# Reordering the start of an eight-layer kernel: row attention ahead of weight preparation, and a weight split moved one layer earlier

**Trace summary.** The page is one execution under the profiler, slowest core; times in us unless marked ns, Lnnn a source line. Parts: engine busy times, 40 slices in busy tenths (PEclk is TensorE's granted clock), DMA queues, the critical chain, the costliest instruction groups (busy, mean ns, idle before and its releaser), DMA issues.

```text
span 1997.9 us, 34342 instructions
## 1 busy us (share of the span) xinstructions
PE 1755.7 (88%) x12026; PEld 1351.8 (68%) x12026; DVE 933.8 (47%) x2428; ACT 887.6 (44%) x1936; POOL 170.6 (9%) x188
## 2 busy tenths in 40 slices
PE   2699997999878999999998799988999849996998
PEld 1588895666556666666665699974666527774887
DVE  3322224555445555555554332225555345554775
ACT  0234342555426666666665344433455415553222
POOL 0200003111000000000000200020111010002000
PEclk9899999999989999999999799998999969997999
DMA  6000000111010000000020000000110000001000
GB/s 227 0 1 1 0 1 22 44 46 46 26 64 1 4 3 3 3 3 0 3 87 5 20 1 1 0 11 17 32 32 22 19 23 23 22 22 64 1 0 21
DMA packets 30264, 46.08 MB, mean 23 GB/s; under 512 B 5044, under 2 KB 25544, under 8 KB 28504
## 3 DMA queue, kind: packets, MB, share of 16 engines
q1 hardware_dynamic: 30168, 44.78, 7.4%
HBM read 30.73 MB, written 1.05 MB: 16 GB/s over the span
## 4 chain that ended last, share of the span: by engine, by line
PE 65%; ACT 14%; DVE 10%; issue 7%; POOL 1%; DMA 0%; ACTq 0%; DVEq 0%; SPq 0%; POOLq 0%
PE probs_ps L638 14%; ACT shared L2091 6%; PE scores L1319 5%; PE scores L626 5%; PE scores L628 4%; PE scores L627 4%; PE probs_ps L1283 4%; PE probs_ps L1286 4%; PE mixed L1299 4%; ACT attn_work L2114 3%; PE scores L1263 3%; PE scores L1265 3%; DVE shared L2037 2%; PE scores L1923 2%; PE misc L1964 2%
## 5 line engine op out<-in xcount | busy, mean ns | idle before, releaser
L638 PEld LDWEIGHTS probs_ps<-w_down,shared 128*128 128x128 f32 x2560 | 303.4, 194 | 8.3 <-issue 0.4
L638 PE MATMUL probs_ps<-w_down,shared 128*128 128x128 f32 x2560 | 305.3, 278 | 0.0
L1495 DVE TENSOR_REDUCE attn_neg_max<-scores 128x4 f32<-128x1024 f32 (+1 forms) x192 | 216.7, 1132 | 137.1 <-PE scores L1265 98.8
L803 DVE SCALAR_TENSOR_TENSOR x<-probs_ps,comb,x 128x128 f32 (+1 forms) x384 | 108.3, 345 | 324.7 <-PE probs_ps L638 323.7
L907 ACT ACTIVATE shared<-scores,l_small 128x512 f32<-128x512 f32 x256 | 171.9, 690 | 186.4 <-PE scores L628 185.2
L1628 ACT ACTIVATE shared<-probs_ps 128x512 f32<-128x512 f32 (+1 forms) x384 | 195.6, 560 | 112.6 <-PE probs_ps L1286 109.2
L2091 ACT ACTIVATE shared<-scores,wide_neg_max 128x384 f32<-128x384 f32 x256 | 152.1, 594 | 162.4 <-DVE wide_neg_max L2026 138.2
L1286 PE MATMUL probs_ps<-attn_q,attn_k_own 128*128 128x256 f32 (+1 forms) x768 | 194.4, 364 | 0.0
L626 PE MATMUL scores<-attn_q,attn_k_own 128*128 128x512 f32 x384 | 164.5, 428 | 12.8 <-DVE attn_q L704 8.4
L2026 DVE TENSOR_REDUCE wide_neg_max<-scores 128x1 f32<-128x384 f32 x256 | 130.7, 552 | 78.4 <-PE scores L1925 78.4
L628 PE MATMUL scores<-attn_q,attn_k_own 128*128 128x512 f32 x384 | 157.3, 410 | 0.0
(11 more groups left out here) (231 smaller groups left out, 2728.8 us busy)
## 6 DMA issues: line engine op xcount, KB each, us to landing
attn_k_own<-attn_work SPq DMA_DIRECT2D x192, 64.0 KB, 2.0
w_up<-in_l_up SPq DMA_DIRECT2D x6, 1024.0 KB, 8.0
w_down<-in_l_down SPq DMA_DIRECT2D x4, 1024.0 KB, 10.7
attn_work<-in_l_mask SPq DMA_DIRECT2D x8, 512.0 KB, 3.9
attn_ctx<-in_ctx_t SPq DMA_DIRECT2D x24, 128.0 KB, 2.4
attn_w<-in_l_w SPq DMA_DIRECT2D x1, 2048.0 KB
xnt<-in_ctx_t SPq DMA_DIRECT2D x1, 1024.0 KB, 5.2
y<-in_l_memory SPq DMA_DIRECT2D x1, 1024.0 KB
```

The source lines that it names most:

```text
L638: ins = nc.tensor.matmul(k.probs_ps[:, e % 2, t * P:(t + 1) * P], k.shared[:, e % 2, f * CW + t * P:f * CW + (t + 1) * P], k.w_down[:, e, ...
L1495: nc.vector.tensor_reduce(self.m.neg_max[:, qt, :, g], scores, AX.X, ALU.max, negate=True).then_inc(self.scores_drained.sem, 1)
```

**Starting point.**

| what | us |
|---|---|
| median of three runs (1994.39 to 1995.92) | 1994.94 |
| profiled execution, its own time | 1999.83 |
| profiled execution, span of the trace | 1997.9 |
| TensorE busy with matmuls | 1755.7 (88%) |
| VectorE, ScalarE, GpSimd busy | 933.8, 887.6, 170.6 |
| TensorE's share of the chain that ended last | 65% |
| share of that chain: ScalarE's exponentials in the wide attention (L2091) | 6% |
| ScalarE's high half of one expert's weights (L933, 24 of them), each | 0.61 |
| GpSimd's low half of one expert's weights (L963), mean of the first 8 | 1.27 |

**Computes.**

```python
def _L0_xattn_ref(inputs, V, K, Wq, Wk, Wv, Wo):      # the row attention: one query row per batch
    x = jnp.broadcast_to(inputs[:, -1, :][:, None, :], (b, S, E))
    ...                                               # q, k, v in 16 heads of 8
    p = softmax(einsum('bhqd,bhkd->bhqk', q, k))
    return einsum('bhqk,bhkd->bhqd', p, v) ... @ Wo.T

def _L0_ffn_ref(x, Wp, sim_matrix, temperature, W1, b1, W2, b2):   # first expert layer, "cosine"
    gate_scores = l2norm(x @ Wp.T) @ l2norm(sim_matrix).T / temperature
    top_v, top_i = jax.lax.top_k(gate_scores, 2)
    ...                                               # comb: softmax of the two, at their experts
    h = gelu(einsum('bsd,edf->ebsf', x, W1) + b1[:, None, None, :], approximate=False)
    return einsum('ebsd,bse->bsd', einsum('ebsf,efd->ebsd', h, W2) + b2[:, None, None, :], comb)

def _L1_ffn_ref(x, fast_b, w_fc, w_proj, u, v, gate):  # the dense layer; its weights depend on no activation
    def _bitlinear(x, w_latent):
        scale = clip(mean(abs(w_latent), axis=1, keepdims=True), 1e-05, None)
        tern = clip(round(w_latent / scale), -1.0, 1.0)
        return x @ ((w_latent + (tern - w_latent)) * scale).T
    r = maximum(_bitlinear(x, w_fc) + gate * (x @ v.T @ fast_b.T @ u.T), 0.0)
    return _bitlinear(r * r, w_proj)

# L2 attention ("wide"): 16 heads of 64, 256 context tokens and 128 memory slots
# L2 expert layer ("softmax"): relu experts, top 2 of softmax(x @ gate_w.T), 8 experts of 128 x 512
```

**Modification.**

`Setup` is no longer a layer of its own. Its gate part is woven into `RowAttention`, which now leads the list, and its dense part becomes `DenseWeights`, run inside the first expert layer's last chunk. The row attention loads and works in two groups of four batches, the context product is formed with the tokens' weights as the stationary side, and the division by the softmax's sum comes after it. The first expert layer's statistics and first normalisation are issued from the row attention's VectorE program. GpSimd's low halves there wait for the normalised first chunk. In the first chunk of the first two expert layers the gate scores and the bias product are issued later. The second expert layer's weights are loaded and split during the wide attention's first batch.

```diff
 class RowAttention:
     def tensor(self, pe):
...
+        for j in range(2):
+            pe.wait_ge(k.loaded_ctx_t[j], 16)
+            for i in range(self.GB):
+                b = self.GB * j + i
+                ins = nc.tensor.matmul(k.scores[i * Q32:(i + 1) * Q32, j, 0:S], self.qk[:, b * Q32:(b + 1) * Q32],
+                                       self.ctx_t[:, b * S:(b + 1) * S], start=True, stop=True)
+            ins.then_inc(done, 1)
+        self.setup.tensor_unit(pe)
...
+        self.setup.tensor_gate(pe)
+        for j in range(2):
+            pe.wait_ge(k.loaded_ctx_n[j], 16)
+            pe.wait_ge(*self.turned[j](1))
+            for t in range(TPB):
+                for i in range(self.GB):
+                    r = slice(i * Q32, (i + 1) * Q32)
+                    ins = nc.tensor.matmul(self.mix_ps[j][r, :], self.pt[:, j, t, r],
+                                           self.ctx_n[:, TPB * (self.GB * j + i) + t, :], start=(t == 0),
+                                           stop=(t == TPB - 1), skip_group_check=True)
+            ins.then_inc(done, 1)
...
     def vector(self, dve, order):
...
-        dve.wait_ge(k.loaded_row, 32)
+        dve.wait_ge(k.loaded_last, 16)
         k.ln_vector_stats(dve, order, self.x_last, 1, self.stats, 0)
...
+        self.vector_add(dve, 0)
+        dve.wait_ge(*self.added(1))
+        after.vector_stats(dve, order, 0)
+        self.vector_pick(dve, 1)
+        self.vector_add(dve, 1)
+        after.vector_scale(dve, order, 0)
+        self.vector_add(dve, 2)
+        after.vector_xnt(dve, order, 0)
+        self.vector_add(dve, 3)
...
     def sync(self, sp):
...
+        sp.dma_start(self.x_last[:, 0, :], ins["x_last"]).then_inc(k.loaded_last, 16)
+        sp.dma_start(k.consts[:], ins["consts"]).then_inc(k.loaded_consts, 16)
+        sp.dma_start(k.ident[:], ins["ident"]).then_inc(k.loaded_ident, 16)
+        sp.dma_start(self.w[:], ins["row_w"]).then_inc(k.loaded_row, 16)
+        sp.dma_start(self.ctx_t[:, 0:half], ins["ctx_t"][:, 0:half]).then_inc(k.loaded_ctx_t[0], 16)
+        sp.dma_start(self.ctx_n[:, tiles[0], :], ctx_n[:, tiles[0], :]).then_inc(k.loaded_ctx_n[0], 16)
+        sp.dma_start(self.ctx_t[:, half:], ins["ctx_t"][:, half:]).then_inc(k.loaded_ctx_t[1], 16)
+        self.setup.sync(sp)
+        sp.dma_start(k.x[:, tiles[0], :], x[:, tiles[0], :]).then_inc(k.loaded_x[0], 16)
+        sp.dma_start(self.ctx_n[:, tiles[1], :], ctx_n[:, tiles[1], :]).then_inc(k.loaded_ctx_n[1], 16)
+        after = self.after
+        after.load_half(sp, 0)
+        sp.dma_start(k.x[:, tiles[1], :], x[:, tiles[1], :]).then_inc(k.loaded_x[1], 16)
+        after.load_half(sp, 1)
+        sp.dma_start(k.causal_raw, ins["causal"]).then_inc(k.loaded_causal, 16)
+        after.extra.sync(sp)
+class DenseWeights:
+    def tensor(self, pe, e):
+        if e == 4:
+            pe.wait_ge(*self.ternary(1))
+            self.turned(0)
+        if e == 6:
+            pe.wait_ge(*self.drained(1))
+            nc.tensor.matmul(self.ps[0:16, 0:D], self.lora[:, 0:16], self.lora[:, 16:16 + D], start=True, stop=True)\
+                .then_inc(self.full.sem, 1)
+        if e == 7:
+            pe.wait_ge(*self.drained(2))
+            nc.tensor.matmul(self.ps[:], self.lora_m[:], self.lora[:, 16 + D:], start=True, stop=True)\
+                .then_inc(self.full.sem, 1)
+        if e == E:
+            pe.wait_ge(*self.drained(3))
+            pe.wait_ge(*self.ternary(2))
+            self.turned(1)
...
 class ExpertLayer:
+        self.split_early = kind == "softmax"
+        self.led = kind == "cosine"
+        self.extra = core.dense_weights if self.led else None
     def tensor_step(self, pe, c, prepare, first=False):
...
             if first and e == 0:
-                self.tensor_route(pe, 0)
-            if first and e == 1 and biased:
+                if self.kind == "cosine":
+                    self.tensor_project(pe, 0)
+                else:
+                    self.tensor_gate(pe, 0)
+            if first and e == 1 and self.kind == "cosine":
+                self.tensor_gate(pe, 0)
+            if first and e == 2 and biased:
                 self.tensor_comb(pe, 0)
-                self.tensor_bias(pe, 0)
             if e:
                 self.tensor_down(pe, c, e - 1)
+            if first and e == 2 and biased:
+                self.tensor_bias(pe, 0)
+            if self.extra and isinstance(c, int) and c == NC - 1:
+                self.extra.tensor(pe, e)
     def gpsimd_prepare(self, pool, order, c, first=False):
         k.ln_pool(pool, order, CH, self.stats, self.rstd, c + 1)
+        first = first and not self.split_early
+        if first and self.led:
+            pool.wait_ge(*self.xnt_ready(1))
         if first:
             self.gpsimd_low(pool, range(0, E // 2))
 class WideAttention:
     def s_batch(self, act, b, first, last):
         for p in range(self.PAIRS):
...
+            if first:
+                self.after.scalar_high(act, p)
     def gpsimd(self, pool, order):
-        with self.k.nc.gpsimd.Fori(0, B) as b, order.turns(b, B, 1):
+        for b in range(2):
+            self.k.ln_pool(pool, order, TPB, self.stats, self.rstd, b + 1)
+        self.after.gpsimd_low(pool, range(E))
+        with self.k.nc.gpsimd.Fori(2, B) as b, order.turns(b - 2, B - 2, 1):
             self.k.ln_pool(pool, order, TPB, self.stats, self.rstd, b + 1)
     def sync(self, sp):
...
         sp.dma_start(self.ctx_t, ins["ctx_t"][:, 0:S]).then_inc(self.ctx_loaded.sem, 16)
+        self.after.load_weights(sp)
```

More of the change, by code:

```diff
@@ L179, in __init__ @@
         self.experts_used = self.attention_done = self.ups_done = None
-        (self.loaded_consts, self.loaded_setup, self.loaded_row, self.loaded_ctx, self.loaded_x, self.loaded_small,
-         self.loaded_stored, self.loaded_causal) = (ctx.enter_context(nc.semaphore("loaded_" + name)) for name in (
-             "consts", "setup", "row", "ctx", "x", "small", "stored", "causal"))
+        (self.loaded_last, self.loaded_consts, self.loaded_ident, self.loaded_row, self.loaded_setup, self.loaded_small,
+         self.loaded_dense, self.loaded_causal, self.loaded_stored) = (
+             ctx.enter_context(nc.semaphore("loaded_" + name)) for name in (
+                 "last", "consts", "ident", "row", "setup", "small", "dense", "causal", "stored"))
+        self.loaded_ctx_t, self.loaded_ctx_n, self.loaded_x = (
+            [ctx.enter_context(nc.semaphore(f"loaded_{name}{j}")) for j in range(2)] for name in ("ctx_t", "ctx_n", "x"))
         self.small_ready = (self.loaded_small, 16 * len(self.small))
@@ L262, in tensor, with tensor_unit @@
+    def tensor_unit(self, pe):
         k, nc = self.k, self.k.nc
-        misc = k.misc
-        pe.wait_ge(k.loaded_consts, 32)
         pe.wait_ge(*self.unit(1))
[L266 to L313, removed]
@@ L315, in vector, with tensor_gate @@
-    def vector(self, dve, order):
-        k, nc = self.k, self.k.nc
-        misc = k.misc
-        dve.wait_ge(k.loaded_setup, 64)
+        nc.tensor.transpose(self.ps[:, 0:E], self.sim[:, 2, :], k.ident[0:E, 0:E]).then_inc(self.full.sem, 1)
+    def tensor_gate(self, pe):
+        k, nc = self.k, self.k.nc
+        pe.wait_ge(k.loaded_setup, 32)
+        pe.wait_ge(*self.unit_t_done(1))
+        nc.tensor.matmul(self.ps[:, 0:E], self.wp[:], self.unit_t[:], start=True, stop=True)\
+            .then_inc(self.full.sem, 1)
@@ L319, in vector, with vector_squares @@
+    def vector_squares(self, dve, order):
+        k, nc = self.k, self.k.nc
+        dve.wait_ge(k.loaded_setup, 32)
         order.mark(nc.vector.tensor_tensor(self.sim[:, 1, :], self.sim[:, 0, :], self.sim[:, 0, :], ALU.mult))
@@ L375, in sync, with __init__, sb, turned @@
             sp.dma_start(t[:], ins[name + "small"]).then_inc(k.loaded_small, 16)
-        sp.dma_start(k.x[:], ins["x"].rearrange("(n p) d -> p n d", p=P)).then_inc(k.loaded_x, 16)
-        sp.dma_start(k.causal_raw, ins["causal"]).then_inc(k.loaded_causal, 16)
-class RowAttention:
[L387 to L393, removed]
+class DenseWeights:
+    def __init__(self, core, memory):
+        self.k = core
+        c = core.count
+        self.full, self.drained, self.ternary = c("dense_full", 4), c("dense_drained", 4), c("ternary_done", 2)
+        nc = core.nc
+        def sb(name, shape):
+            return core.ctx.enter_context(nc.sbuf_tensor(name, shape, F32))
+        self.lora = sb("lora", [16, 16 + D + 512])
+        self.lora_m = sb("lora_m", [16, D])
+        self.scale = sb("tern_scale", [P, 2, 3, 4])
+        work = memory.work[:, 2 * NG * S:5 * NG * S].rearrange("p (j n) -> p j n", j=3)
+        self.w, self.a, self.b = (work[:, i].rearrange("p (j n) -> p j n", j=2) for i in range(3))
+        self.fct = self.a[:, 0, :]
+        self.ps = core.mixed
+    def sync(self, sp):
+        k, ins = self.k, self.k.ins
+        sp.dma_start(self.w, ins["l1_latent"]).then_inc(k.loaded_dense, 16)
```

(198 more changed lines are left out.)

251 lines of the change are left out of this document (102 added, 149 removed).

**Forecast.** The prediction saw no throughput limit where the change acts, but chains of short operations handed between engines. Its terms, -48 + 5 - 9 + 4 = -48 us, gave 1947 us, with 1934 to 1960 in 8 of 10.

**After the run.** The kernel now needs 2.9% less time.

The changed kernel took 1937.94 us (median of four runs, 1935.81 to 1938.70) against 1995.03 before: a ratio of 0.9712, with a 95% interval of 0.9695 to 0.9729. Timed again on another occasion it took 1934.45 us against 1994.81 (0.9700, 0.9686 to 0.9713). It is 57 to 60 us faster.

What follows compares the result with a forecast made beforehand.

Steps and rivals of the forecast that it cites:

- The start: Kernel start: with the row attention in front, the first expert on TensorE comes at 34 us instead of 75.08.
- 11 were foreseen: Row attention's chain of 41.6 us: halved mixing product, normalisation without GpSimd's copies beside it and overlapping groups take 11 us off.
- The mixing product's own fall: Row attention: the mixing product, 7.04 us in one piece, is halved, as part of the 11 us.
- the context's second half: Row attention at the start: waiting for the second half of the context gives about 1 us back.
- The routing's later place: First expert layer, first to third expert: 20 us instead of 26.8, with the combining moved two experts later.
- The dense weights in the last chunk: First expert layer's last chunk: TensorE's transposes, two products and a tail copy lie on the path, some 5 us given back.
- The copies in the wide attention: Wide attention's first batch: eight ScalarE copies of 0.61 us, where ScalarE is often last, give 4 us back.
- The loss that the prediction feared: ScalarE waits for 4 MB of weights in the wide attention and the last chunk stalls on dense-weight handshakes: near 2000 us.
- The second layer's entry: Second expert layer, normalisation (4.88 us beside GpSimd) and first to third expert (20 us): 9 us less without the splitting.
- The two terms given back: Dense weights in the last chunk, 5 us, and ScalarE copies in the wide attention, 4 us, both added to the time.
- its largest term: Start to the first layer's third expert: it starts at 54 us rather than 101.91, 48 us gained.

**Why the prediction was right on the time, and where steps of it failed.**

1947 us was predicted (1934 to 1960) and 1937.9 measured, 1934.45 on the second occasion: inside the range, but at its lower end. The main cause of the gain was foreseen: the start was a chain, and VectorE's forming of weights that are needed only later stood at its head. Putting the dense weights alone back in front cost 15.4 us in the times and 19.5 us at the first expert in the trace, and that is the largest single part of the 45.0 us by which the first expert came earlier (75.08 to 30.10 us).

**The start, predicted at 34 us, was 30.1.** With the dense weights alone back in front of the new row attention the other pieces can be read apart. VectorE then began at 6.28 us instead of 13.06, since the weights' loads no longer stood behind the context's: 6.8 us. The forming itself was 3.5 us shorter without the gate part. From the row attention's first operation to the first expert it was 26.4 us (23.25 to 49.65) instead of 41.6, so 15.2 less where 11 were foreseen. Those lie in four stretches: 2.2 up to the scores, 6.4 up to the end of the mixing product, 4.5 up to the end of the sums in `x` that the first chunk needs, 2.0 to the expert. Of these only the overlap of the two groups was tried alone: with all four additions ahead of the statistics the first expert came 3 to 4 us later. The mixing product's own fall, from 7.04 us to two times 1.08 where the prediction counted on half, is read from the traces.

Two waits took part of that back. In the changed kernel itself the row attention's chain is 27.9 us (2.17 to 30.10), because VectorE's gate part, issued ahead of the first group's maximum, waits until 11.11 us for its load; the prediction gave about 1 us back for the context's second half, and 1.5 went. The normalisation fell by 3.8 us (4.88 to 1.12), as GpSimd's low halves now wait for it, but then the first of these halves ends last before the first expert, a wait that the prediction does not name. The chain of the kernel after:

```profile
27.81 0.70 DVE attn_q L839
28.51 0.07 issue
28.58 1.27 POOL attn_k_own L1129
29.85 0.25 issue
30.10 0.77 PE scores L750
```

Before, TensorE began 0.04 us after VectorE's last operation; now it is 1.6 us. That is why only 2.0 us are left of the last stretch.

**The routing's later place, predicted to save 6.8 us, saved 5.6** from the first expert to the fourth (33.2 to 27.6 us), and 8.5 in a second execution of the changed kernel (24.7 us). The two differ in TensorE's clock: over that stretch the granted clock was 0.83 of full in the first and 0.93 in the second. With the old order of the routing products alone put back, TensorE idled 6.05 us for the routing weights, the down product behind that wait took 5.42 us instead of 3.57, and the kernel took 1947.86 us. The prediction speaks of the combining as moved by two experts; in the diff it moves by one, and the bias product by two down products.

**The dense weights in the last chunk, predicted to give back 5 us, gave back about 2.** The chain of the kernel after shows what they put on TensorE:

```profile
242.49 0.44 PE mixed L347 x4
...
255.58 0.32 PE mixed L357 x2
...
262.44 1.05 PE mixed L361 x2
...
267.26 0.44 PE mixed L347 x4
```

That is 2.25 us, with no wait beside it, and with the dense weights alone put back in front the stretch from the first expert to the next attention was 2.25 us shorter. At the start, in the kernel before, the same pieces had taken 1.11, 0.60, 2.07 and 1.11 us, with TensorE idle around them: 4.9 us, about the size of the term.

**The copies in the wide attention, predicted to give back 4 us, gave back 0.7; this step failed.** It took ScalarE for the engine that ends last. The timeline of ScalarE in the kernel after, around two of the copies (L1081):

```profile
564.67 0.70 ACT L1081 ACTIVATE attn_k_own<-w_up 128x512 fp32r<-128x512 f32 x1
566.88 0.58 ACT L2264 ACTIVATE shared<-scores,wide_neg_max 128x384 f32<-128x384 f32 x1 [1.51 <-PE probs_ps L2112]
...
571.52 0.69 ACT L1081 ACTIVATE attn_k_own<-w_up 128x512 fp32r<-128x512 f32 x1
574.01 0.58 ACT L2264 ACTIVATE shared<-scores,wide_neg_max 128x384 f32<-128x384 f32 x1 [1.80 <-DVE wide_neg_max L2199]
```

After these two copies ScalarE still waits 1.5 and 1.8 us, after the eight of the batch 0.6 to 2.3, for TensorE or for VectorE's maximum. ScalarE has a large share of the chain there because each pair of heads passes through it, but at the end of a pair it has a gap, and the copy was put into the gap. The batch that holds the copies took 68.6 us with them and 67.9 without. The loss that the prediction feared, ScalarE waiting there for the weights' load and the last chunk stalling on the dense weights, did not come: no copy there and no product of the dense weights waited.

**The second layer's entry, predicted at 9 us less, was 11.4 less:** 6.0 to the first expert (3.75 of it in the normalisation, 4.88 to 1.13, and 2.05 in the two halves of the activations, 3.19 to 1.14) and 5.4 from there to the fourth (6.9 in the second execution). Here the prediction had the cause half wrong: it put all of the 9 us down to the splitting. With the split alone put back at the entry, 4.8 of the 6.0 us to the first expert came back and none of the rest; the kernel took 1942.83 us against 1934.45 beside it. With the old order of the routing alone put back, the way from the first expert to the fourth was 27.5 us instead of 20.9. So the second part came from the routing's place.

The two terms given back, 9 us together, were thus 6 us too large. The gains at the start and at the entry were taken about 5 us too small. Together that makes 59 us where 48 were foreseen, near the 57 to 60 us of the two timings. All these misses lie on one side and none made up for another; the forecast held because its largest term, 48 us up to the first layer's experts, was right within 3 us in the first execution (50.5 up to the fourth expert) and within 5 in the second (52.5), and because the range was wide enough for the rest. The second timing lies 0.45 us above its lower end.

**What to carry to other kernels.**

At the start of a kernel, list what each engine's first work waits for and who waits for it: weights that are first used three layers later belong in a stage where the engine that forms them has gaps and the one that transposes them is already running. Cost such moved work by the gaps of the place where it lands, and not by the engine's share of the chain: is there idle time before the engine's next operation that the moved work can fill? Here eight copies of 0.6 to 0.7 us cost 0.7 us in all. When work is held back so that it does not disturb a chain, look whether its first piece now ends that chain. And a short operation on VectorE that sits on the chain should not run beside a queue of GpSimd work that nobody waits for yet.

**What the runs showed of the hardware.**

VectorE and GpSimd held each other up. VectorE's four normalising operations, 1.13 us together in the changed kernel, took 4.88 us (1.22 each) beside GpSimd's subtractions of 1.27 us, one of them ending just after each subtraction, while GpSimd's own took 1.31 in the mean (10.45 us for eight). The Trainium skill, "SBUF — State Buffer", section "Who interferes with whom", says that a VectorE operation in a two-port mode, which a TENSOR_SCALAR like these can enter, and GpSimd contend for a port pair that whoever issues first holds for its whole instruction, with the other blocked. The trace agrees in the times, 1.22 beside 1.27 us; which mode VectorE ran in, no run shows.

TensorE's clock at the entry of a layer differed between executions of one kernel. Over the stretch from the first expert to the fourth of the first layer the granted clock was 0.83 of full and the stretch 27.6 us in one execution of the changed kernel, 0.93 and 24.7 us in another; in the second layer 0.85 and 20.9 us, 0.93 and 19.4 us.

The mixing product became 3.6 times shorter (32 passes in 7.04 us before; twice 16 in 15.24 to 17.18 us after). Before, its weight loads were busy 6.90 of the 7.04 us; after, 0.63 us for the first 16 of them, with the 32 columns of token weights as the stationary side, each batch in its own 32 columns of the array. Four transposes shortly ahead of it took 1.12 us in both kernels, so TensorE's speed was no different. The Trainium skill, "TensorE: Matmul & The Clock Gate", Part 3, says that products of few columns at different positions of the array run side by side; 16 passes in 1.08 us agree with that. This was read from the traces and not tried alone.
